# One fp32 stream a core, multiplied with its rows in halves

**Profiler page.** The page is one execution under the profiler, slowest core; times in us unless marked ns, Lnnn a source line. Parts: engine busy times, 40 slices in busy tenths (PEclk is TensorE's granted clock), DMA queues, the critical chain, the costliest instruction groups (busy, mean ns, idle before and its releaser), DMA issues.

```text
span 61.6 us, 649 instructions; the slowest of 8 cores (60.1 to 61.6 us)
## 1 busy us (share of the span) xinstructions
PE 28.6 (46%) x198; PEld 22.4 (36%) x198; DVE 33.8 (55%) x60; ACT 25.3 (41%) x29; POOL 0.2 (0%) x4
## 2 busy tenths in 40 slices
PE   0003032519607906912999691635517629960000
PEld 0000020218307606702898491524415509830000
DVE  3215000599439998703882599958829429637000
ACT  1720031570091082046916906646166569930000
POOL 1000000000000000000000000000000000000000
PEclk9999999999999999999999999999999997569955
DMA  0693989999999999999999999999999951000000
GB/s 0 147 300 87 286 248 269 292 337 320 329 333 299 319 311 350 319 324 322 344 294 269 320 290 330 317 295 359 313 317 300 334 205 48 0 5 28 20 21 11
DMA packets 5339, 14.81 MB, mean 240 GB/s; under 512 B 594, under 2 KB 1746, under 8 KB 5330
## 3 DMA queue, kind: packets, MB, share of 16 engines
q1 hardware_dynamic: 5328, 14.72, 77.7%
q10 hardware_dynamic: 2, 0.00, 0.0%
HBM read 14.65 MB, written 0.07 MB: 239 GB/s over the span
## 4 chain that ended last, share of the span: by engine, by line
DMA 62%; PE 17%; ACT 5%; SPq 3%; DVE 3%; issue 2%
DMA x_int<-x 62%; PE acc L578 17%; ACT x_bf L360 5%; SPq L235 2%; SPq L275 1%; DVE excess L518 1%; DVE sums L467 1%; PE acc L591 0%; DVE bad L522 0%; DVE safe L459 0%; DVE general L524 0%; DVE recip L422 0%; DVE per_sb L476 0%
## 5 line engine op out<-in xcount | busy, mean ns | idle before, releaser
L578 PE MATMUL acc<-w_parts,x_bf 128*128 128x195 bf16 x196 | 28.4, 315 | 26.5 <-ACT x_bf L360 20.5
L578 PEld LDWEIGHTS acc<-w_parts,x_bf 128*128 128x128 bf16 x196 | 22.3, 121 | 32.2 <-issue 18.6
L360 ACT CAST x_bf<-x_int 128x908 bf16<-128x908 uint32 (+3 forms) x23 | 22.6, 997 | 27.7 <-DMA x_int<-x 27.7
L402 DVE TENSOR_TENSOR seen<-seen,x_bf 128x908 bf16<-128x908 bf16 (+3 forms) x21 | 14.5, 691 | 10.4 <-ACT x_bf L360 9.9
L390 DVE TENSOR_TENSOR w_parts<-w_parts 128x520 f32<-128x520 f32 (+1 forms) x13 | 8.6, 660 | 10.3 <-DMA w_parts<-w 10.3
L393 DVE TENSOR_TENSOR w_parts<-w_parts 128x520 bf16<-128x520 f32 (+1 forms) x13 | 9.3, 714 | 0.0
L337 ACT ACT_TABLE_LOAD x1 | 1.3, 1283 | 1.3 <-PEq L141 1.3
L346 ACT ACTIVATE over_one<-x_bf,minus_two 128x454 bf16<-128x454 bf16 (+1 forms) x2 | 1.2, 578 | 0.1
L591 PE MATMUL acc<-bad,ones_col 128*1 128x7 f32 x2 | 0.2, 168 | 2.0 <-DVE bad L522 2.0
L407 DVE TENSOR_TENSOR seen<-seen 128x956 bf16<-128x956 bf16 (+1 forms) x2 | 1.0, 520 | 0.0
L591 PEld LDWEIGHTS acc<-bad,ones_col 128*1 128x1 f32 x2 | 0.1, 80 | 2.3 <-issue 2.3
(11 more groups left out here) (6 smaller groups left out, 0.5 us busy)
## 6 DMA issues: line engine op xcount, KB each, us to landing
x_int<-x SPq DMA_DIRECT2D x5, 908.0 KB, 14.6
x_int<-x SPq DMA_DIRECT2D x9, 454.0 KB, 15.0
w_parts<-w SPq DMA_DIRECT2D x11, 260.0 KB, 11.4
x_int<-x SPq DMA_DIRECT2D x2, 540.0 KB, 7.4
x_int<-x SPq DMA_DIRECT2D x4, 227.0 KB, 14.6
w_parts<-w SPq DMA_DIRECT2D x2, 162.5 KB, 8.5
x_int<-x SPq DMA_DIRECT2D x1, 270.0 KB, 3.2
x_int<-x SPq DMA_DIRECT2D x1, 125.5 KB, 7.8
```

The costliest lines, as they stand in the source:

```text
L360: nc.scalar.copy(x_bf[:, c % RING, 0:plan.x_len(c)], x_int[:, plan.x_cols(c)].bitcast(U32)).then_inc(cast, 1)
L402: nc.vector.tensor_tensor(seen[:, 0:n], seen[:, 0:n], x_bf[:, c % RING, 0:n], ALU.max).then_inc(dve_checked, 1)
L578: last = nc.tensor.matmul(acc[0:g.width, g.first_bank + b, 0:n], stationary, moving, start=(t == g.first_tile), stop=(t == g.end_tile - 1))
```

**Old kernel.**

| | before |
|---|---|
| times of three executions, us | 63.54, 66.0, 64.85 (median 64.85) |
| span of the profiled execution, slowest core (core 2), us | 61.6 |
| spans of the 8 cores, us | 60.1 to 61.6 |
| mean granted TensorE clock of the cores | 0.833 to 0.947 |
| busy on core 2: PE, PE weight load, DVE, ACT, us | 28.6, 22.4, 33.8, 25.3 |
| DMA on core 2 | 14.81 MB in 5,339 packets, mean 240 GB/s |
| the chain that ended last, shares | DMA 62%, PE 17%, ACT 5% |
| issue of the result's store on core 2, us | 55.98 |

**Computes.**

```python
def _norm_rows(emb, s):
    mask = s != 0
    safe = jnp.where(mask, s, jnp.ones_like(s))
    return jnp.where(mask[:, None], emb / safe[:, None], emb)

decades = _norm_rows(d @ W_dec, jnp.sum(d, axis=1))
movies = m @ W_mov
decades = _norm_rows(decades, jnp.sum(m, axis=1))
categories = _norm_rows(c @ W_cat, jnp.sum(c, axis=1))
persons = _norm_rows(p @ W_per, jnp.sum(p, axis=1))
companies = _norm_rows(q @ W_com, jnp.sum(q, axis=1))
return jnp.concatenate([decades, movies, categories, persons, companies], axis=1)
```

**Patch.** Weights and counts of a core now form one stream in tile order: a tile is 64 words of fp32 weights and then its rows' counts, each chunk contiguous in DRAM, and all of the stream stays in SBUF. Six chunks, the same for all roles, are issued before the role is read. ScalarE casts int32 to fp32 in place; nothing is cast to bf16, split or compared with 1, and the second pass is gone. TensorE holds the 64 weight columns as stationary twice, once for each half of the array's columns, and streams half of the tile's rows past each; the result is transposed, 64 features of one half of the rows over 64 of the other. The counts of ones come from ones as stationary, past which the row counts are streamed. VectorE adds most tiles up first into a few accumulators; on persons cores TensorE counts tiles 52 to 72 itself, and the last three. GpSimd sets the ones. The division is a reciprocal of a count that has 1e-30 added to it, limited to 1, times the sum. The shares of the tables change a little.

```diff
+HEAD_CHUNKS = [640, 1024, 1600, 2000, 2000, 2000]
+CHUNK = 1800
...
-PER_ROWS, MOV_ROWS, COM_ROWS = 227, 406, 540
+PER_ROWS, MOV_ROWS, COM_ROWS = 230, 400, 512
 PER_REST = BATCH - ROLE_OF.count(PERSONS) * PER_ROWS
 MOV_REST = BATCH - ROLE_OF.count(MOVIES) * MOV_ROWS
 COM_REST = BATCH - COM_ROWS
...
-FIRST = [1, 2, 2]
-W_TILES = 9
 PLANS = [
-    Plan([("persons", N_PER, PER_ROWS)], FIRST + [8] * 6 + [4] * 8 + [4, 2, 2, 2, 2, 1]),
-    Plan([("movies", N_MOV, MOV_ROWS)], FIRST + [4] * 11 + [3, 2, 2, 1, 1, 1]),
-    Plan([("companies", N_COM, COM_ROWS), ("movies", N_MOV, MOV_REST)],
-         FIRST + [3] * 5 + [9] * 4 + [6, 5, 4, 3, 2, 2, 1]),
-    Plan([("companies", N_COM, COM_REST), ("persons", N_PER, PER_REST)],
-         FIRST + [3] * 5 + [8] * 8 + [7, 6, 5, 4, 4, 3, 2, 2, 1], act_checks=(9, 12, 15)),
+    Plan([("companies", N_COM, COM_ROWS, 1, 2), ("movies", N_MOV, MOV_REST, 4, 4)],
+         [(4, 4), (4, 4), (2, 2), (2, 2), (2, 2), (2, 2), (1, 1), (1, 0), (1, 0), (1, 0)]),
+    Plan([("movies", N_MOV, MOV_ROWS, 2, 2)],
+         [(4, 2), (2, 2), (2, 2), (2, 2), (1, 1), (1, 1), (1, 0), (1, 0)]),
+    Plan([("companies", N_COM, COM_REST, 1, 2), ("persons", N_PER, PER_REST, 6, 8)],
+         [(8, 4), (8, 4), (4, 4), (4, 4), (2, 0), (2, 0), (2, 0)]),
+    Plan([("persons", N_PER, PER_ROWS, 4, 4)],
+         [(4, 4), (4, 4), (2, 2), (2, 2), (2, 2), (2, 2), (1, 1), (1, 0), (1, 0), (1, 0)], (52, 73)),
 ]
...
+    def w_at(self, t):
+        return self.start + t * self.pitch
+    def x_at(self, t):
+        return self.w_at(t) + LF
...
+        self.steps, self.adds, total = [], [], 0
+        for g in self.groups:
+            t = 0
+            while t < g.tiles:
+                chunk = next(c for c, end in enumerate(self.ends) if g.x_at(t) + g.rows <= end)
+                n = sum(1 for k in range(t, g.tiles) if g.x_at(k) + g.rows <= self.ends[chunk])
+                parts = -(-n // g.cast_tiles) if chunk < tail_chunk else 1
+                n = -(-n // parts)
+                if chunk >= tail_chunk:
+                    added = tail[chunk - tail_chunk][1]
+                else:
+                    added = 0 if g.last and t in range(*by_tensor) else n
+                self.steps.append(Step(g, chunk, t, t + n, added))
+                total += -(-added // g.adders)
+                self.adds.append(total)
+                t += n
+        g = self.groups[-1]
+        used = [min(s.shared - s.first, g.adders) for s in self.steps]
+        self.counted_at, end = {}, g.adders
+        for k in range(len(self.steps)):
+            most = max(used[k + 1:], default=0)
+            if self.steps[k].group is g and most < end:
+                self.counted_at.setdefault(min(k + 2, len(self.steps) - 1), []).append((most, end, k))
+                end = most
...
         @block.sync
         def _(sp):
+            def load(c, begin, end):
+                sp.dma_start(stream[:, begin:end],
+                             stream_in[P * begin:P * end].rearrange("(p n) -> p n", p=P)).then_inc(loaded[c], 16)
+            for c in range(len(HEAD_CHUNKS)):
+                load(c, PLANS[PERSONS].begins[c], PLANS[PERSONS].ends[c])
+            def run(plan):
+                for c in range(len(HEAD_CHUNKS), len(plan.ends)):
+                    load(c, plan.begins[c], plan.ends[c])
+                left = ALL_STORED
                 if plan.small:
+                    sp.wait_ge(cat_ready, 1)
+                    sp.dma_start(*place(plan.small, out_cat, cat_sb)).then_inc(stored, 16)
+                    left -= 32
...
+        @block.gpsimd
+        def _(pool):
+            nc.gpsimd.memset(ones[:, :], 1.0).then_inc(ones_set, 1)
...
+                for k, s in enumerate(plan.steps):
+                    g = s.group
+                    act.wait_ge(loaded[s.chunk], 16)
+                    if k + 1 < len(plan.steps):
+                        nc.scalar.copy(x_tiles(g, s.first, s.end, F32),
+                                       x_tiles(g, s.first, s.end, I32)).then_inc(act_cast, 1)
+                    else:
+                        nc.scalar.copy(halves(s, 0, F32), halves(s, 0, I32)).then_inc(act_cast, 1)
...
+                def add(*args):
+                    adds[0] += 1
+                    nc.vector.tensor_tensor(*args, ALU.add).then_inc(added_once, 1)
+                    dve.wait_ge(added_once, adds[0])
+                def scaled(dst, src, n):
+                    return nc.vector.scalar_tensor_tensor(out=dst, in0=recip[:, 0:n], scalar=1.0, in1=src,
+                                                          op0=ALU.min, op1=ALU.mult)
...
+                def finish(i, g):
+                    n = g.half
+                    dve.wait_ge(counted, i + 1)
+                    link(nc.vector.reciprocal(recip[:, 0:n], acc[:, g.count_bank, 0:n]))
+                    if g.table == "movies":
+                        src = dec_once[:, 0:n]
                     else:
+                        dve.wait_ge(main_done, i + 1)
+                        src = acc[:, g.main_bank, 0:n]
+                    dst = outputs[g.table][1]
+                    scaled(dst[:, 0:n], src, n).then_inc(last_ready if g.last else first_ready, 1)
+                    if not g.last:
+                        dve.wait_ge(first_ready, 1)
+                def add_up(s):
+                    g = s.group
+                    x = x_tiles(g, s.first, s.end, F32)
+                    for t in range(0, s.shared - s.first, g.adders):
+                        here = min(g.adders, s.shared - s.first - t)
+                        into = added[:, g.added_at:g.added_at + here * g.rows].rearrange("p (t n) -> p t n", t=here)
+                        add(into, into, x[:, t:t + here])
+                for k, s in enumerate(plan.steps):
+                    if s.shared > s.first:
+                        dve.wait_ge(act_cast, k + 1)
+                        add_up(s)
+                    assert adds[0] == plan.adds[k]
+                    if plan.small and k == SMALL_CAST_STEP:
+                        dve.wait_ge(small_loaded, 32)
+                        nc.vector.tensor_copy(xs_f[:, :], xs_int[:, :]).then_inc(small_cast, 1)
+                    if plan.small and k == SMALL_FINISH_STEP:
+                        finish_small()
+                    if k == plan.finish_step:
+                        finish(0, plan.groups[0])
+                dve.wait_ge(loaded[len(plan.ends) - 1], 16)
+                nc.vector.tensor_copy(halves(s, 1, F32), halves(s, 1, I32)).then_inc(dve_cast, 1)
+                i = len(plan.groups) - 1
+                finish(i, plan.groups[i])
...
+            def multiply(g, t):
+                for h in range(2):
+                    x_at = g.x_at(t) + h * g.half
+                    last = nc.tensor.matmul(acc[h * LF:(h + 1) * LF, g.main_bank, 0:g.half],
+                                            numbers[:, g.w_at(t):g.w_at(t) + LF], numbers[:, x_at:x_at + g.half],
+                                            start=t == 0, stop=t == g.tiles - 1)
+                return last
+            def count_rows(g, rows, stop):
+                for h in range(2):
+                    last = nc.tensor.matmul(acc[h * LF:(h + 1) * LF, g.count_bank, 0:g.half], ones[:, 0:LF],
+                                            rows[:, h * g.half:(h + 1) * g.half], start=False, stop=stop)
+                return last
...
+            def run(plan):
+                pe.wait_ge(ones_set, 1)
+                pe.wait_ge(speck_set, 1)
+                for k, s in enumerate(plan.steps):
+                    g = s.group
+                    pe.wait_ge(act_cast, k + 1)
+                    if s.first == 0:
+                        specks(g.count_bank, 0, g.half)
+                    if k + 1 == len(plan.steps):
+                        for first, end, step in plan.counted_at.get(k, []):
+                            count_adders(plan, g, first, end, step)
+                        pe.wait_ge(dve_cast, 1)
+                    for t in range(s.shared, s.end):
+                        last = count_rows(g, numbers[:, g.x_at(t):g.x_at(t) + g.rows],
+                                          g.last and t == g.tiles - 1)
+                    if k + 1 == len(plan.steps):
+                        last.then_inc(counted, 1)
+                    for t in range(s.first, s.end):
+                        last = multiply(g, t)
+                    if s.end == g.tiles:
+                        last.then_inc(main_done, 1)
+                    if plan.small and k == SMALL_MULTIPLY_STEP:
                         multiply_small(plan.small)
+                    if k == plan.count_step:
+                        before = plan.groups[0]
+                        count_adders(plan, before, 0, before.adders, k - 1).then_inc(counted, 1)
+                    if k + 1 < len(plan.steps):
+                        for first, end, step in plan.counted_at.get(k, []):
```

(141 more changed lines are left out.)

425 lines of the change are left out of this document (76 added, 349 removed).

**Predicted.** The incoming stream bounds all but the ends; savings of 1.3 (hole), 0.6 (cast), 2.0 (matmuls) and 1.0 us (check) sum to -4.9, with 0.4 given back for TensorE lagging: 60.3 us, between 57.5 and 65.5.

**Outcome.** The kernel now needs 7.7% less time.

The median went from 64.75 us to 59.22 us (four executions of each; 58.46 to 60.24 after). The ratio, taken from the undisturbed executions, is 0.923, with a 95% interval of 0.903 to 0.943. In that one the slowest core, core 1 (role movies), has a span of 58.5 us.

The account below looks back on a forecast made before the run.

Parts of the forecast that it names:

- the term for the check: At the kernel's end: the check of the counts, its matmul and the branch on its answer vanish, saving 1.0 us.
- The hole near 5 us: In the incoming stream near 5 us, a slice at 87 GB/s should close through loads issued before the role: about 1.3 us.
- The last cast and the last matmuls: After the last input: 0.6 us off the last cast, shared by two engines, and 2.0 off TensorE's last matmuls.
- the named risk: TensorE becomes the bound, working until about 64 us, for a time of 69 us; slower by over 2% had chance 0.15.
- The estimate of 0.3 us for a pair of halves: On TensorE: 0.3 us for a half of 115 columns against 64 weight columns; 126 pairs take 38 us if halves run at once.
- the bad case: On TensorE: if the two halves of a pair don't run at once, 126 pairs take 76 us, against some 45 of stream.
- the prediction's 69: Time in us if TensorE becomes the bound, from halves overlapping only partly or a 1.2 GHz clock for half the stream.
- The stream's bytes: Input stream of a persons core: bytes hardly move, from 28,616 words a partition to 28,812.

Follow-up runs that it names:

- undisturbed profile: Second profile of the same changed kernel, nothing altered, from an execution whose cores had no lowered clock: 57.18 us, spans of 54.7 to 55.4 us.

**Why the forecast came out right, and what in it was wrong.**

**The main cause of the gain is the end behind the last store.** The kernel before closed with a check that no input was above 1: VectorE reduced a maximum, a matmul carried it over the partitions, and SyncE, VectorE and TensorE read the answer and branched past a second pass that never ran. From the issue of the last store to the end of the span it took 5.97 us (median of the cores), and the changed kernel takes 2.23 to 2.37: 3.6 to 3.7 us of a gain of 5.5 in the medians. Taking the branches and the second pass alone out of the kernel before brought this stretch to 4.79 us, and taking the answer out too to 3.12, with 61.28 and 59.61 us against 63.65. Putting an answer and branches back into the changed kernel brought it to 5.79 us and the time to 63.72, against 64.88 of the kernel before on that chip. The last 0.9 us of the stretch, from 3.12 to 2.23, stay when the check is gone and belong to other differences between the two kernels. The persons role moved to the front of the code, as in the kernel before, gives 0.4 of them back on the persons cores.

**A second cause is the slowest core, which the prediction did not have.** In the undisturbed executions on one chip the kernel before took 63.65 us and the changed one 57.18, 6.5 less. The median core's span went only from 59.8 to 55.2 us, 4.6 less. The rest is that the slowest core stood 2.0 us above the median core and now stands 0.2 above it. Before, it was core 7 (companies and persons), with a mean granted clock of 0.84. By the medians of all executions this part is 1.2 us and not 1.8.

**The step that failed is the term for the check.** The prediction put 1.0 us on the check, its matmul and its branch, because their rows on the engines add up to little more. Taken out of the kernel before, they gave 2.9 us behind the store; put into the changed kernel, they cost 3.6. Of the 2.9, 1.2 went with the reads, the branches and the second pass, and 1.7 with the answer itself. In the changed kernel with the answer put back, the answer was there 1.1 us after the result and the span ended 4.7 us after the answer, with no engine busy in between. On core 0 before, seven instruction transfers fall between the store and the end, and on that core of the changed kernel none. The Trainium skill, page "Runtime: NRT & Kernel Launch", section "Instruction fetch mechanics", says that a taken branch to code outside the small window that an engine holds makes it fetch that code first. The transfers after the answer agree with it, but their number does not set the length: core 0 with the answer put back has two in 5.8 us, and core 0 before seven in 5.9. Which engine waited for which is not in the trace, so that fetching is what fills these 4.7 us is argued, and how they divide among reading the word, the branch and the fetching was not measured.

**The hole near 5 us closed only in part, and not by the six chunks.** The prediction took 1.3 us off the stream since six chunks are asked for before the role is known. Over the first 8 us the four persons cores took in 166 GB/s on average before and 190 in the profile of the changed kernel (189 in the undisturbed one): 8 us x 24 GB/s is 0.19 MB, or 0.6 us of a stream of some 325 GB/s. The low slice is still there, at 180 and 162 GB/s on the pages of the two profiles and at 77 on core 2 in the first, where nothing moved from 4.8 to 5.4 us though all six chunks had been issued by 3.7. With three early chunks instead of six the first 8 us carried 191 GB/s and the last store was issued 0.1 us later, at 52.96 us. So asking for more before the role is known does not fill the slice. What holds it down is open, and so is what gave the 0.6 us.

**The last cast and the last matmuls** were taken for 0.6 and 2.0 us. On core 0 the cast went from 0.96 to 0.59 us, and TensorE's last run from 3.1 us to 2.2; on core 2 it had been 4.0, with a granted clock of 0.52 from 52 us on, near the 1.2 GHz level, against 2.4 in the undisturbed profile. VectorE's epilogue grew instead, from 1.0 to 1.2 us, since the reciprocal is taken of 115 counts a partition (0.89 us) and not of 2 (0.15 us). All in all the last store was issued 1.0 us earlier, where the prediction had 3.5.

**So the nearness of the number is luck.** The prediction had most of the gain ahead of the last store and the runs have most of it behind it. What it took too large ahead of the store (3.5 us, and 1.0 measured), it took too small behind it (1.0 us, and 3.6 measured), and the slowest core was not in the sum. The errors nearly cancelled: 4.5 us forecast, 5.5 measured.

**TensorE, the named risk, was sized too high.** The estimate of 0.3 us for a pair of halves, worked out from products against 128 weight columns, measured 0.20 us at full clock in the chain's end, loads and all. 126 pairs at that pace are 25 us, not 38; TensorE was busy for 31.5 us on the page of the undisturbed profile, and the stream hides them. That the two halves run at once, which the prediction left open, is shown: with the rows streamed whole past weights held once, a tile takes 0.39 us and the kernel 68.58 us, 3.7 more than the kernel before on that chip. The Trainium skill, page "TensorEngine Tiling (Array Packing)", section "Key Properties", states that different tiles of the array can load and multiply in parallel; two column tiles in fp32 agree, 0.20 against 0.39 us. So the bad case was real. That the 68.6 us measured are the prediction's 69 is chance: it had 69 for halves that overlap in part or for a low clock, and 76 us of TensorE for halves one after the other, which at 0.39 us a tile are 49.

**The stream's bytes** were as forecast, and its rate rose a little: on core 0 it was 329 and 335 GB/s between 16 and 48 us in the two profiles, against 317 before and 323 in the kernels before without branches or answer. On core 7 the old stream had been held up by the weight ring: TensorE began its first matmul there at 19.5 us, SyncE waited 21.9 us in all for TensorE, and in the stretch from 32 to 40 us the core took in 270 GB/s. In the changed kernel TensorE begins as late on that core, at 19.0 us, but no load waits for it, and the core takes in 339 GB/s. This fits with core 7 being no longer behind the others. No run takes the ring away alone, so its share is not measured.

**What to carry to other kernels.**

Read the stretch behind the last store as closely as the stream: the time from the last store's issue to the end of the span shows what a late answer, a branch and a body that never runs cost, though no engine is busy. An answer and a branch on it at the very end cost some 3 to 4 us of span here. Where the metric is the slowest core, compare the slowest and the median core before and after. Where one program serves several roles, the order of the roles in the code is a parameter to be timed, and it should favour the cores on which a late start hurts.

**What the runs showed of the hardware that was not expected.**

- TensorE's first matmul can wait for long after its first tile is cast, by its role's place in the code. In the changed kernel it began at 11.6 us on core 1 and 19.0 us on core 7; with the persons body moved to the front it began at 21.0 and 29.6 us, and on the persons core 0 at 5.3 instead of 11.4 us. In most of these views "issue" is what ended the idle time. The order of the bodies is the only difference between the two kernels, so it causes the delay.
- The delay does not go by how much code is skipped. In the changed kernel core 0 skips three bodies in one branch and begins at 11.4 us; core 7 skips two bodies in two branches and begins at 19.0. Over both orders TensorE begins at 4.7 to 5.8 us where no branch past a body is taken, at 11.4 to 12.5 after one, at 19.0 to 21.0 after two and at 29.6 after three. It is no rule for every kernel: in the kernel before without its second pass, core 1 takes one such branch and begins at 5.6 us. That each taken branch has to fetch code behind the stream's transfers would explain the steps, but is argued only.
- On persons cores the changed kernel's TensorE also stops for 2.9 to 3.7 us from about 14 us on (undisturbed profile), again ended by "issue", in the middle of straight code. On core 0 it then does 11 pairs of halves from 18 to 22 us, 0.36 us each at a granted clock of 1.00, before it reaches 0.20 us a pair; why is open. It catches up under the stream.
- VectorE's reciprocal from PSUM took 0.48 us for 52 columns, 0.89 for 115 and 1.41 for 200, about 6 ns a further column. With the answer transposed, the epilogue pays this on the path that sets the end.
